# One table of places for every engine's order, a ring of six exponential tiles, and other places for the jobs of the first and last batch

**Profile.** How to read it: one execution, slowest core, us unless ns; L and a number is a source line. 1 busy time by engine, 2 the same in 40 slices (tenths; PEclk the granted TensorE clock), 3 DMA queues, 4 the chain that set the end, 5 groups by cost and what they waited for, 6 DMA issues and landing times.

```text
span 302.4 us, 4278 instructions
## 1 busy us (share of the span) xinstructions
PE 272.4 (90%) x1579; PEld 130.0 (43%) x1579; DVE 197.7 (65%) x227; ACT 176.2 (58%) x214; POOL 157.9 (52%) x143
## 2 busy tenths in 40 slices
PE   8999397598979999999899999999999988899973
PEld 6447244233534444444444454446444433344422
DVE  6485355556777677887577668785876778864113
ACT  3224034456667768676448677674667666655760
POOL 3933639998199999993003069960000399900000
PEclk9999687989999999999999999999999999999999
DMA  7717839739773934399318933695159500101002
GB/s 240 214 44 217 192 53 121 175 61 120 138 245 52 125 37 152 98 117 173 126 69 109 109 83 122 96 121 171 54 86 121 90 2 4 33 3 69 1 0 72
DMA packets 16020, 31.11 MB, mean 103 GB/s; under 512 B 2232, under 2 KB 8248, under 8 KB 14656
## 3 DMA queue, kind: packets, MB, share of 16 engines
q1 hardware_dynamic: 15168, 30.15, 50.9%
q10 hardware_dynamic: 832, 0.69, 0.8%
HBM read 20.21 MB, written 10.49 MB: 102 GB/s over the span
## 4 chain that ended last, share of the span: by engine, by line
PE 59%; DVE 18%; DMA 13%; issue 4%; SPq 2%; POOL 1%; ACT 1%; DVEq 0%; ACTq 0%; POOLq 0%
PE o_ps L1018 15%; DVE maxima L660 14%; PE job_ps L794 12%; PE pair_ps L990 11%; PE pair_ps L1003 9%; DMA stack<-qk_scratch 6%; PE job_ps L908 4%; DMA stack<-max_rows 3%; DVE qk_lo L676 2%; DMA w_raw<-wqkvT 2%; DMA qk_scratch<-qk_lo 2%; SPq L313 1%; PE pair_ps L882 1%; PE job_ps L849 1%; PE pair_ps L794 1%
## 5 line engine op out<-in xcount | busy, mean ns | idle before, releaser
L660 DVE TENSOR_REDUCE maxima<-pair_ps 128x2 f32<-128x1024 f32 x128 | 155.5, 1222 | 69.1 <-PE pair_ps L990 69.1
L513 ACT ACTIVATE probs<-pair_ps 128x1024 f32<-128x1024 f32 x128 | 130.8, 1025 | 65.6 <-PE pair_ps L1003 64.9
L990 PE MATMUL pair_ps<-stack 48*128 48x512 f32 x256 | 64.5, 500 | 8.2 <-DMA stack<-qk_scratch 7.6
L1018 PE MATMUL o_ps<-probs,vals 128*32 128x512 f32 x512 | 69.0, 612 | 0.8 <-ACT probs L513 0.8
L1003 PE MATMUL pair_ps<-stack 49*128 49x512 f32 x256 | 57.1, 444 | 9.8 <-DVE maxima L660 7.0
L990 PEld LDWEIGHTS pair_ps<-stack 48*128 48x128 f32 x256 | 24.2, 186 | 56.9 <-issue 40.0
L389 POOL TENSOR_TENSOR vals<-v_new,row 128x256 f32<-128x256 f32 x16 | 11.3, 733 | 48.5 <-ACT v_new L545 48.2
L1003 PEld LDWEIGHTS pair_ps<-stack 49*128 49x128 f32 x256 | 24.4, 187 | 28.3 <-DVE maxima L660 18.8
L488 POOL TENSOR_TENSOR prod<-amap,x_tok 128x1024 f32<-128x1024 f32 x12 | 28.6, 2382 | 0.9
L372 POOL TENSOR_TENSOR x_lo<-x_raw,x_hi 128x1024 fp32r<-128x1024 f32 x3 | 7.1, 2375 | 32.9 <-ACT x_hi L519 32.8
L490 POOL TENSOR_TENSOR y<-y,prod 128x1024 f32<-128x1024 f32 x8 | 19.1, 2382 | 0.6
(11 more groups left out here) (134 smaller groups left out, 297.2 us busy)
## 6 DMA issues: line engine op xcount, KB each, us to landing
stack<-qk_scratch SPq DMA_DIRECT2D x42, 256.0 KB, 8.9
qk_scratch<-qk_hi SPq DMA_DIRECT2D x16, 256.0 KB, 5.4
qk_scratch<-qk_lo SPq DMA_DIRECT2D x16, 256.0 KB, 5.8
x_tok<-x SPq DMA_DIRECT2D x4, 512.0 KB, 14.3
out<-y SPq DMA_DIRECT2D x8, 256.0 KB, 2.2
x_raw<-xT SPq DMA_DIRECT2D x3, 512.0 KB, 5.9
fa_now<-fa_rows SPq DMA_DIRECT2D x4, 256.0 KB, 7.7
stack<-qk_scratch SPq DMA_DIRECT2D x6, 128.0 KB, 4.7
```

The costliest lines, as they stand in the source:

```text
L513: nc.scalar.activation(probs[:, t % 4, :, :], ps[:, :, :], ACT.Exp, scale=SCALE).then_inc(exp_done, 1)
L660: nc.vector.tensor_reduce(maxima[:, gg % 2, :, pair, i], pair_ps[SLOT["S", u]][:, :, :], AX_X, ALU.max, negate=True).then_inc(s_reduced, 1)
L990: ins = nc.tensor.matmul(pair_ps[SLOT["S", u]][:, a, :], stack[64 * a:64 * a + ROWS, 0, p, i * P:(i + 1) * P], stack[64 * a:64 * a + ROWS, ...
L1018: ins = nc.tensor.matmul(o_ps[h * VW:(h + 1) * VW, :], vals[:, j, gg % G * HG + h, :], probs[:, (2 * k + h // 2) % 4, h % 2, :], start=(j ...
```

**Timings so far.**

- time, median of 3 (lowest to highest): 307.48 us (306.29 to 308.24)
- span of the profiled execution: 302.4 us (one execution, 4278 instructions)
- TensorE busy: 272.4 us, 90%
- VectorE busy: 197.7 us, 65% (155.5 us of it the 128 maxima, 1222 ns each)
- ScalarE busy: 176.2 us, 58% (130.8 us of it the 128 exponentials, 1025 ns each)
- GpSimd busy: 157.9 us, 52%
- S, T and W on TensorE: 64.5, 57.1 and 69.0 us
- DMA: 31.11 MB, mean 103 GB/s

**Reference program.**

```python
q, k, v = split(x @ Wqkv.T + bqkv)
attn = softmax(q @ k.T / sqrt(16))
coh  = sigmoid(tanh(concat(x, cond) @ Wc1.T + bc1) @ Wc2.T + bc2)
mod  = attn * coh; mod = mod / (mod.sum(-1) + 1e-8)
fp   = layernorm(relu(cond @ We1.T + be1) @ We2.T + be2)
fa   = softmax(fp @ pe.T)
mod  = (1 - 0.21) * mod + 0.21 * fa
x = x + (mod @ v) @ Wout.T + bout
x = x + hamilton(q_left, hamilton(ifft(fft(x) * gate), conj(q_right)))
```

**Patch.** Every engine's order now comes from one sorted list of places. T stands 0.3 of a step before S of the same step. W comes 1.7 steps later than before (3.7 for the last). VectorE and ScalarE have the same list with small lags. The exponentials have a ring of six tiles, where there were four; two of these tiles also hold `dir_part` and `w_dir`, which are used only at the start. In the first batch dq1 and dk1 stand ahead of q0 and k0 ahead of the first S; v0, v1 come earlier, k1 later, and cond, coh0, fpre, coh1 ahead of step 8, max0 right behind it. `fore` (the first part of the last output) moves from step 38 to 47.9 of the last batch, behind tok3.

```diff
-JOB_STEPS = {"max0": 9, "max1": 17, "max2": 25, "max3": 33, "coh0": 2, "coh1": 6, "z": 7, "v1": 10, "zt": 11,
-             "q0": -20, "k0": -18, "q1": -14, "k1": -10, "v0": -6, "field": 27,
-             "tok0": 24, "tok1": 32, "tok2": 40, "tok3": 48, "back0": 36, "back1": 52, "out0": 60, "out1": 62}
-FIRST_STEPS = {"k0": 0, "dq1": 1, "dk1": 2, "q1": 3, "k1": 4, "v0": 5, "v1": 6, "cond": 7, "norms": 7, "coh0": 8,
-               "max0": 9, "fpre": 9, "coh1": 10, "z": 11, "zt": 13, "fpair": 16, "flog": 20}
-LAST_STEPS = {"tok3": 46, "back1": 47, "out0": 48, "out1": 49}
+RING = 6
+T_AT = -0.3
+AT = {'max0': 9.6, 'max1': 17.401, 'max2': 25.602, 'max3': 33.397, 'coh0': 2.031, 'coh1': 6.605, 'z': 7.606,
+ 'v1': 10.226, 'zt': 11.508, 'q0': -19.05, 'k0': -17.99, 'q1': -13.889, 'k1': -9.488, 'v0': -5.787,
+ 'field': 35.314, 'tok0': 24.515, 'tok1': 32.501, 'tok2': 40.517, 'tok3': 48.602, 'back0': 36.619,
+ 'back1': 52.32, 'out0': 60.021, 'out1': 62.022}
+FIRST_AT = {'k0': -6.397, 'dq1': -7.527, 'dk1': -7.359, 'q1': 3.003, 'k1': 6.885, 'v0': 1.185, 'v1': 2.706,
+ 'cond': 5.107, 'norms': 8.445, 'coh0': 5.653, 'max0': 8.516, 'fpre': 7.093, 'coh1': 7.112, 'z': 9.113,
+ 'zt': 10.497, 'fpair': 11.79, 'flog': 20.961, 'q0': None}
+LAST_AT = {'tok3': 47.399, 'back1': 53.184, 'out0': 63.002, 'out1': 72.903, 'fore': 47.902}
+WEIGH_LAG = [1.7]
+ALONE_LAG = 3.7
+SPLIT_AT = 4.793
+DVE_LAG = {'q': 2.8, 'k': 0.4, 'q0': 0, 'k0': 1.4, 'q1': 0.5, 'k1': 1.1, 'out': 0.8}
+ACT_LAG = {'v': 0, 'coh': 0, 'max': 0, 'W': 0.7}
 BEFORE = ["dq0", "dk0", "q0"]
-FORE_STEP = 38
-LATE = ("q0", "q1", "k0", "k1", "out0", "out1")
+def places():
+    table = [(n, "S", n) for n in range(STEPS)] + [(n + LEAD + T_AT, "T", n) for n in range(STEPS)]
+    alone = (STEPS - LEAD) // 2
+    table += [(2 * k + LEAD + 1.5 + (WEIGH_LAG[k % len(WEIGH_LAG)] if k < alone - 2 else ALONE_LAG), "W", k)
+              for k in range(STEPS // 2)]
+    for b in range(B):
+        own = {**AT, **((FIRST_AT, {}, THIRD_AT, LAST_AT)[b])}
+        for name, at in own.items():
+            if at is not None:
+                table.append((PER_BATCH * b + at, "J", (name, b)))
+    table += [(-9 + n, "J", (name, 0)) for n, name in enumerate(BEFORE)]
+    table += [(PER_BATCH * b + SPLIT_AT, "X", b + 1) for b in range(B - 1)]
+    return sorted(table, key=lambda place: place[0])
...
+PE_PLAN = [(kind, what) for _, kind, what in PLACES if kind != "X"]
+DVE_PLAN = [(kind, what) for _, kind, what in sorted(PLACES, key=lambda p: p[0] + lag_of(p[1], p[2], DVE_LAG))]
+ACT_PLAN = [(kind, what) for _, kind, what in sorted(PLACES, key=lambda p: p[0] + lag_of(p[1], p[2], ACT_LAG))]
...
-        w_dir = sb("w_dir", [P, KT, 512])
-        dir_part = sb("dir_part", [P, 2, S], F32R)
-        probs = sb("probs", [P, 4, 2, S])
+        probs = sb("probs", [P, RING, 2, S])
+        dir_part = probs[:, RING - 2].bitcast(F32R)
+        w_dir = probs[:, RING - 1]
...
-                    wait(act, av_done, t // 2 - 1)
+                    wait(act, av_done, t // 2 - RING // 2 + 1)
...
-                nc.scalar.activation(probs[:, t % 4, :, :], ps[:, :, :], ACT.Exp, scale=SCALE).then_inc(exp_done, 1)
+                nc.scalar.activation(probs[:, t % RING, :, :], ps[:, :, :], ACT.Exp, scale=SCALE).then_inc(exp_done, 1)
```

More of the change, by code:

```diff
@@ L44 @@
-LAST_STEPS = {"tok3": 46, "back1": 47, "out0": 48, "out1": 49}
+T_AT = -0.3
+AT = {'max0': 9.6,
+ 'max1': 17.401,
+ 'max2': 25.602,
+ 'max3': 33.397,
+ 'coh0': 2.031,
+ 'coh1': 6.605,
+ 'z': 7.606,
+ 'v1': 10.226,
+ 'zt': 11.508,
+ 'q0': -19.05,
+ 'k0': -17.99,
+ 'q1': -13.889,
+ 'k1': -9.488,
+ 'v0': -5.787,
+ 'field': 35.314,
+ 'tok0': 24.515,
+ 'tok1': 32.501,
+ 'tok2': 40.517,
+ 'tok3': 48.602,
+ 'back0': 36.619,
+ 'back1': 52.32,
+ 'out0': 60.021,
+ 'out1': 62.022}
+FIRST_AT = {'k0': -6.397,
+ 'dq1': -7.527,
+ 'dk1': -7.359,
+ 'q1': 3.003,
+ 'k1': 6.885,
+ 'v0': 1.185,
+ 'v1': 2.706,
+ 'cond': 5.107,
+ 'norms': 8.445,
+ 'coh0': 5.653,
+ 'max0': 8.516,
+ 'fpre': 7.093,
+ 'coh1': 7.112,
+ 'z': 9.113,
+ 'zt': 10.497,
+ 'fpair': 11.79,
+ 'flog': 20.961,
+ 'q0': None}
@@ L45 @@
+THIRD_AT = {}
+LAST_AT = {'tok3': 47.399, 'back1': 53.184, 'out0': 63.002, 'out1': 72.903, 'fore': 47.902}
[4 more added lines that the diff above has]
+ACT_LAG = {'v': 0, 'coh': 0, 'max': 0, 'W': 0.7}
 BEFORE = ["dq0", "dk0", "q0"]
 EARLY = 15
-FORE_STEP = 38
-LATE = ("q0", "q1", "k0", "k1", "out0", "out1")
-def jobs_by_step():
-    table = {}
-    for b in range(B):
[L57 to L62, removed]
@@ L65 @@
-JOBS = jobs_by_step()
-LAST_STEP = max(JOBS)
-ORDER = [(name, 0) for name in BEFORE] + [job for n in range(LAST_STEP + 1) for job in JOBS.get(n, [])]
-PLACE = {job: n for n, job in enumerate(ORDER)}
[L71 to L84, removed]
@@ L87 @@
-EVENTS = events()
+def places():
[3 more added lines that the diff above has]
+              for k in range(STEPS // 2)]
+    for b in range(B):
+        own = {**AT, **((FIRST_AT, {}, THIRD_AT, LAST_AT)[b])}
[5 more added lines that the diff above has]
+    return sorted(table, key=lambda place: place[0])
@@ new lines, in lag_of @@
+def lag_of(kind, what, lags):
+    name = what[0] if kind == "J" else kind
+    return lags.get(name, lags.get(name.rstrip("0123"), 0.0))
+PLACES = places()
+PE_PLAN = [(kind, what) for _, kind, what in PLACES if kind != "X"]
+DVE_PLAN = [(kind, what) for _, kind, what in sorted(PLACES, key=lambda p: p[0] + lag_of(p[1], p[2], DVE_LAG))]
+ACT_PLAN = [(kind, what) for _, kind, what in sorted(PLACES, key=lambda p: p[0] + lag_of(p[1], p[2], ACT_LAG))]
+ORDER = [what for kind, what in PE_PLAN if kind == "J" and what[0] != "fore"]
@@ L89 @@
+PLACE = {job: n for n, job in enumerate(ORDER)}
+EVENTS = [(kind, n) for kind, n in PE_PLAN if kind in "ST"]
 ALONE = len(EVENTS) - LEAD
@@ L94, with bank_of @@
          for n, event in enumerate(EVENTS)}
+def bank_of(job):
+    if PLACE[job] < EARLY:
+        return PLACE[job] % 4
+    return 0
 def before_in_bank(job):
[L99 to L102, removed]
+    same = [other for other in ORDER[:PLACE[job]] if bank_of(other) == bank_of(job)]
+    return same[-1] if same else None
 def last_early(bank):
@@ L254, in bank @@
         def bank(job):
-            n = PLACE[job] % 4 if PLACE[job] < EARLY else 0
-            return (job_ps[:, :], o_ps[:, :], pair_ps[2][:, 0, :], pair_ps[2][:, 1, :])[n]
+            return (job_ps[:, :], o_ps[:, :], pair_ps[2][:, 0, :], pair_ps[2][:, 1, :])[bank_of(job)]
         block = ctx.enter_context(nc.Block())
@@ L639, in _ @@
             act.wait_ge(ld_col, 16)
[L640 to L651, removed]
+            for kind, n in ACT_PLAN:
+                if kind == "X":
+                    x_high(n)
+                elif kind == "T":
+                    exponentials(n)
+                elif kind == "W" and n % IT == IT - 1 and n // IT != G * B - 2:
+                    attention_out(n // IT)
+                elif kind == "J":
+                    evacuate(n)
         @block.vector
@@ L768, in _ @@
             dve.wait_ge(ld_col, 16)
[L769 to L772, removed]
+            for kind, n in DVE_PLAN:
+                if kind == "S":
                     reduce_scores(n)
[L774 to L784, removed]
+                elif kind == "W" and n == IT * (G * B - 1) - 1:
+                    attention_out(n // IT)
+                elif kind == "J":
+                    evacuate(n)
         @block.tensor
@@ L1012, in weigh_values @@
                     pe.wait_ge(v_ready, gg + 1)
-                    if gg:
-                        pe.wait_ge(o_raw_done, gg)
-                    else:
+                    wait(pe, o_raw_done, gg)
+                    if gg == 0:
                         pe.wait_ge(*read_out(last_early(1)))
@@ L1018, in weigh_values @@
                     ins = nc.tensor.matmul(o_ps[h * VW:(h + 1) * VW, :], vals[:, j, gg % G * HG + h, :],
-                                           probs[:, (2 * k + h // 2) % 4, h % 2, :], start=(j == 0), stop=(j == IT - 1))
+                                           probs[:, (2 * k + h // 2) % RING, h % 2, :], start=(j == 0), stop=(j == IT - 1))
                 ins.then_inc(av_done, 1)
@@ L1026, in _ @@
             pe.wait_ge(ld_x, 16)
[L1027 to L1030, removed]
+            for kind, n in PE_PLAN:
+                if kind == "S":
                     scores_for_max(n)
[L1032 to L1037, removed]
+                elif kind == "T":
+                    scores(n)
+                elif kind == "W":
+                    weigh_values(n)
+                elif n[0] == "fore":
                     output_fore()
-                for job in JOBS.get(n, []):
-                    run_job(job)
+                else:
+                    run_job(n)
 def kernel(x, cond_256, L0_cond_Wqkv, L0_cond_bqkv, L0_cond_Wout, L0_cond_bout, L0_cond_Wc1, L0_cond_bc1,
```

**Forecast.** TensorE was taken as the bound through the middle, leaving the opening, stalls on slots and the end to win: 5.5 + 3 + 1 = 9.5 us, so 298 us, range 292 to 304.

**Outcome.** Faster: a run takes 4.0% less time than it did.

The new kernel takes 295.39 us (median of 4 runs, 294.12 to 296.47), the kernel before 306.88 us beside it; the ratio is 0.9604, 95% interval 0.9545 to 0.9663 (the two medians alone give 0.9626, inside it). Measured again later in another group of runs, it took 293.20 us (ratio 0.956, 0.9504 to 0.9615). Some executions of most of the kernels are over 1.5% above the kernel's fastest, and all medians and ratios from here on are of the others, the fast ones. The new kernel's two medians are thus 2.2 us apart, and the kernel before took 306.88, 304.85, 303.84 and 305.53 us in four: a difference of less than 3 us between kernels of different groups is not resolved by the times alone, and the ratio to the kernel before of the same group is given beside them.

A forecast was written before the change was run, and what follows sets the result against it.

The forecast's parts named there:

- The opening: First batch up to stack half 1: half 1 issued some 5 us earlier with the same work done, gaining 5 to 6 us.
- the load of x and the writes of q and k: Opening: with dq1 and dk1 ahead of q0, these transfers, issued from 19.88 us on, start about 2 us earlier.
- coh0, fpre and coh1: Opening: these jobs, with cond, go ahead of step 8 into TensorE's idle 5 us; no size of their own.
- the row of the maxima: Opening: with max0 straight behind step 8, its row starts moving about 1.5 us after the step, before 4.87 us.
- T ahead of S: Middle: the 7.0 us behind maxima mostly go, S behind an exponential gives some back: net 3 us.
- The ring of six: Middle: six exponential tiles cost nothing and take the later weighing out of ScalarE's way; no gain of its own given.
- The end: From 290 us on: the output's first half fills the gap between tok3 and back1, gaining about 1 us.
- The strongest other side: Loads collide, half 1 still lands near 57 us, new ScalarE and VectorE stalls: 309 us; slower by over 1% chance 0.04.

The follow-up runs named there:

- the quicker half 1: New kernel with maxima's transpositions 0.5 to 0.7 step earlier, first batch's k1 and norms earlier, coh0, fpre, coh1, z, zt, fpair back behind S8: 305.78 us, ratio 1.0007.
- half a step: New kernel with the maxima's transpositions 0.5 to 0.7 of a step earlier in every batch but for the first max0: 311.35 us, ratio 1.0136.

**Why the prediction was right.**

The forecast was 298 us in a range of 292 to 304 us, faster; the kernel took 295.39 us, 11.5 us less than before. The cause is the order of the engines' work: with every old place written back into the new code the kernel took 305.88 us beside 304.85 us of the kernel before (ratio 1.0032, 0.9972 to 1.0092). The largest part is the opening of the first batch, then T (the tile that ScalarE exponentiates) ahead of S (the tile that VectorE reduces), then the end: with the old opening alone 300.88 us (ratio 0.9876), with S ahead of T 297.94 (0.9809), with the old end 297.38 us (0.9747), where the new kernel has 0.9604. All three are clear of the new kernel's interval, and three ways to count put them in this order: 5.5, 2.6 and 2.0 us by the times, 9.1, 4.5 and 4.1 us by the profiled spans, about 8, 6 and 4 us by the ratios. The sizes are less certain: the times add to 10 of the 11.5 us, the ratios to 19 where the whole is 13 us. That the first sum comes out near is no proof that the parts add.

- **The opening, forecast at 5 to 6 us: size right, its parts wrong, and so in part luck.** I expected the load of x and the writes of q and k behind it 2 us earlier because the second pair of direct projections runs ahead of q0. The load was issued 5.3 us earlier (14.61 us, before 19.88), the first write 3.6 us (16.66, before 20.30), the last 2.9 us (18.85, before 21.79), and half 0 was read back 5.9 us earlier (21.25, before 27.17). The other 3.0 us came from what I had not thought of: the writes were no longer four in a burst behind x but went out as each part was ready, and the read-back followed 2.4 us behind the last of them, where it had been 5.4 us. Putting only these two projections back cost 3.1 us (298.46 us, ratio 0.9804), and there the four writes were a burst again. I also expected gain from coh0, fpre and coh1, small jobs moved in front of step 8 into TensorE's idle 5 us. With them moved back behind it the kernel took 294.42 us, no measurable loss, and step 8 started at 29.30 us against 32.66 us: with half 0 early there was no such wait left to fill. The two errors went opposite ways. That the row of the maxima would leave 1.5 us behind step 8 (before 4.87 us) held: it left 1.3 us behind it.
- **Carried to the end.** The lead is 6.4 us when stack half 1 is first used (S16, 51.86 against 58.26 us), 5.2 us at its lowest (S19), and 10.9 us at the end of the span.
- **T ahead of S, forecast at 3 us net: right, with two terms missing.** With S first T waited 12.4 us for VectorE's maxima, with T first none of that, against 4.6 us of S behind exponentials and 3.7 us more for late rows of the maxima. I had named the first two of these terms and not the third: the row of the maxima goes through a transfer that took 5.95 us beside others, T now comes a little sooner behind it, and one such wait takes the lead from 9.6 to 6.6 us between S88 and S96. The other missing term is the clock, 0.988 of full speed with S first and 0.971 with T first. The net loss with S first was 2.6 us by the times and 4.5 us by the spans.
- **The ring of six "costs nothing and takes the later weighing out of ScalarE's way": right, and I did not see how much hangs on it.** In the new order four tiles cost 14.2 us (309.59 us), nearly all of it behind the last dozen exponentials, where the last eight weighings come two steps later. With four tiles and the old end the time was 296.34 us. Ring and late weighings are one change.
- **The end, forecast at 1 us: mis-sized, 2.0 us by the times, 2.2 us in the traces from the exponential of T112 on.** I had only the gap of 1.1 us between tok3 and back1, which fore fills. The later weighings also remove a wait of 0.8 us behind the last exponentials and let the last three run in 2.94 us without a gap.
- **The strongest other side** was that the earlier loads collide and half 1 still lands near 57 us. It landed at 51 us, its last load about as long as before (12.84 against 13.37 us), and it stayed so with the writes beside it held back (12.85 us, 295.54 us).

The clock gave nothing: its mean was 0.977 before and 0.971 after. Taken over the span, that is 7.0 us of lost clock before and 8.5 us after (estimates: 0.023 of 302.4 and 0.029 of 291.5 us). It still falls behind long waits, in the new kernel after the 4.0 us wait for half 1 (busy time by windows: us, then busy us of PE, PEld, DVE, ACT, POOL, granted clock, DMA share, GB/s):

```profile
45.00:50.00 5.00, 2.06 (x14) 0.54 (x14) 2.38 (x3) 2.62 (x3) 4.91 (x16) 1.00 0.95 121
50.00:55.00 5.00, 3.98 (x17) 1.35 (x19) 2.36 (x2) 1.14 (x2) 4.76 (x4) 0.51 0.49 184
55.00:60.00 5.00, 5.00 (x18) 2.66 (x22) 1.61 (x2) 2.24 (x4) 4.84 (x3) 0.50 0.53 82
```

From 50 to 60 us TensorE was granted half its clock, 1.2 of 2.4 GHz, so the 4 us wait costs TensorE about 5 us of work more (an estimate: 10 us at half clock do the work of 5). The Trainium skill, "TensorE: Matmul & The Clock Gate", section "HAM oscillation — how this bites in real kernels", describes just this: a wait for a transfer between two bursts of matmuls, and the next burst starts at the lower clock. The trace agrees here; and behind the 2.36 us wait for a row, shorter than the waits of 3 to 5 us in the Trainium skill's example, the grant is 0.66 from 200 to 205 us as well (0.50 from 201 to 203 us).

What stays open: why the stack's loads take 12.8 us; whether the shorter landing of q and k comes from their spread or from the longer lead of the load of x ahead of them; where the 5.7 us of TensorE's shorter busy time come from; what the lags of VectorE and ScalarE and the other moved jobs (k0, v0, v1, k1) give, which were put back only with others; and whether the quicker half 1 gains anything with the maxima where the new kernel has them.

**What to carry to other kernels.**

Follow a start-up chain by the queue that issues the transfers, not by the engine that waits: a load whose permission came late held all the writes behind it, and moving two matmul groups brought the read-back 5.9 us forward, while work moved into the wait itself gave nothing measurable. When tiles take turns in few slots, count what stands between a tile and the reader of its slot for every pair of positions, and give the longest stretch to the slower reader (here VectorE's 1.22 us against ScalarE's 1.02 us), but look then at what else the moved tile waits for. A job bank with one buffer makes the distance between two jobs a constraint of its own: half a step cost 18.2 us here, and moving a consumer back (the last weighings) without the deeper ring 14.2 us.

**What the runs showed that I had not expected.**

- The last of the stack's loads takes 12.84 us with 1 MB of writes beside it and 12.85 us without.
- Four writes of 256 KB issued in a burst right behind a load of 512 KB had landed 5.4 us after the last issue; issued over 2.2 us, with the load 2 us ahead of the first, 2.4 us after it.
- Behind a wait of only 2.36 us TensorE's clock was halved: the grant was 1.00 up to 200 us and 0.50 from 201 to 203 us.
- Two engines that take turns through a ring that is too short lose more than the waits: TensorE was busy 7.9 of each 10 us there, but at 0.50 to 0.65 of its clock.
